# A four-layer graph network on one core: 30 dense tiles and 19 gathered in pairs, in a program without loops, with the strips in opposite order in every second layer

**Profile.** The page is one execution under the profiler, slowest core; times in us unless marked ns, Lnnn a source line. Parts: engine busy times, 40 slices in busy tenths (PEclk is TensorE's granted clock), DMA queues, the critical chain, the costliest instruction groups (busy, mean ns, idle before and its releaser), DMA issues. The chain is left out here.

```text
span 2260.4 us, 62263 instructions
## 1 busy us (share of the span) xinstructions
PE 2014.2 (89%) x22544; PEld 1809.7 (80%) x22544; DVE 1101.2 (49%) x3400; ACT 550.6 (24%) x1138; POOL 1289.4 (57%) x1579
## 2 busy tenths in 40 slices
PE   1005999999999988999999999999999999999998
PEld 1003888888888877999999989999999989999997
DVE  6885676767677742333333323333333334444444
ACT  3123555455445520111111101111111111111111
POOL 3303354546454516766666647766666377666663
PEclk8555999999999989999999999999999999999999
DMA  3514556465546466666666656666666566666664
GB/s 128 178 65 112 186 168 209 154 212 163 201 163 215 159 224 222 226 218 214 214 214 214 204 205 228 221 215 215 216 216 214 201 228 240 229 226 227 230 225 133
DMA packets 141027, 448.13 MB, mean 198 GB/s; under 512 B 34896, under 2 KB 91344, under 8 KB 131904
## 3 DMA queue, kind: packets, MB, share of 16 engines
q1 hardware_dynamic: 81232, 283.70, 32.6%
q0 software_dynamic: 59632, 162.22, 25.1%
HBM read 350.56 MB, written 95.25 MB: 197 GB/s over the span
## 5 line engine op out<-in xcount | busy, mean ns | idle before, releaser
L1197 POOL DMA_INDIRECT f_msg<-h_dram,f_idx x1216 | 1164.1, 957 | 336.2 <-issue 304.1
L1104 PE MATMUL f_ps_agg<-f_a,hp 128*128 128x256 f16 (+1 forms) x8232 | 1064.1, 272 | 4.5 <-ACT f_sums L1146 3.2
L1104 PEld LDWEIGHTS f_ps_agg<-f_a,hp 128*128 128x128 f16 x8232 | 739.7, 98 | 76.6 <-issue 5.2
L1104 PE MATMUL f_ps_build<-f_a,hp 128*128 128x256 f16 (+1 forms) x5096 | 602.6, 269 | 0.0
L1104 PEld LDWEIGHTS f_ps_build<-f_a,hp 128*128 128x128 f16 x5096 | 453.6, 98 | 44.0
L1069 PE MATMUL f_ps_gather<-f_hot_dst,f_msg 128*128 128x64 f16 (+1 forms) x4864 | 350.2, 195 | 21.4 <-DMA f_msg<-h_dram,f_idx 10.9
L1259 DVE SCALAR_TENSOR_TENSOR f_y<-f_ps_proj,f_c_sum,vec 128x256 f32<-128x256 f32 x196 | 94.5, 482 | 534.3 <-PE f_ps_proj L1053 533.7
L1135 ACT ACTIVATE f_a<-f_ps_build 128x392 f16<-128x392 f32 x544 | 268.9, 497 | 315.3 <-PE f_ps_build L1022 302.3
L1069 PEld LDWEIGHTS f_ps_gather<-f_hot_dst,f_msg 128*128 128x128 f16 x4864 | 303.3, 98 | 44.5 <-issue 14.1
L1194 POOL TENSOR_TENSOR f_pace<-f_pace 128x1 f32<-128x1 f32 x256 | 58.3, 228 | 352.9 <-PE f_ps_gather L1069 348.1
L1022 PE MATMUL f_ps_build<-f_hot_key,f_hot_lo 128*128 128x196 f16 x1088 | 228.7, 259 | 33.9 <-DVE f_hot_lo L1230 30.9
(11 more groups left out here) (129 smaller groups left out, 1014.7 us busy)
## 6 DMA issues: line engine op xcount, KB each, us to landing
f_a<-f_a_dram SPq DMA_DIRECT2D x51, 3136.0 KB
f_a_dram<-f_a SPq DMA_DIRECT2D x17, 3136.0 KB, 11.3
f_msg<-h_dram,f_idx POOLq DMA_INDIRECT x1216
h_dram<-hp SPq DMA_DIRECT2D x147, 128.0 KB
hp<-in_x_dram SPq DMA_DIRECT2D x7, 896.0 KB, 5.4
h_dram<-hp SPq DMA_DIRECT2D x7, 896.0 KB
f_res<-in_x_dram SPq DMA_DIRECT2D x49, 128.0 KB
f_x_dram<-f_res SPq DMA_DIRECT2D x49, 128.0 KB
```

The source lines that it names most:

```text
L1104: last = nc.tensor.matmul(self.ps_sums(strip)[:, k, 0:width], self.hp[:, layer % 2, h, part, k * P:(k + 1) * P], self.a_sb[:, b, h, 0:widt ...
L1197: pool.indirect_dma_start(out=self.msg[:, j, :], out_offset=None, in_=self.h_dram[strip.layer], in_offset=bass.IndirectOffsetOnAxis(ap=sel ...
```

**Old kernel.**

| engine | busy us | share |
|---|---|---|
| TensorE matmul | 2014.2 | 89% |
| TensorE weight load | 1809.7 | 80% |
| VectorE | 1101.2 | 49% |
| ScalarE | 550.6 | 24% |
| GpSimd | 1289.4 | 57% |

**Computes.**

```python
x = x + agg0(relu(layernorm(x) * gamma + beta))          # layer 0
x = layernorm(x)
h = relu(sage(x, W1)); h = relu(sage(h, W2)); h = sage(h, W3)   # layers 1 to 3
return layernorm(x + h)

def sage(x, src, dst, Wl, bl, Wr, n):                    # layer 0 has the same form
    msg = x[src]
    agg = segment_sum(msg, dst, num_segments=n)
    mean = agg / maximum(deg, 1.0)[:, None]
    return mean @ Wl.T + bl + x @ Wr.T
```

**Change tried.**

- 30 tiles are dense (15 full strips) and 19 are gathered. The gathered ones form nine units of two tiles with 36 chunks each and one unit of one tile with 17: 341 chunks a layer instead of 304. Every chunk adds to 64 destinations.
- The loops over strips are unrolled: the whole program is straight, ordered by a plan in steps of one source tile, and chunks follow at a fixed pace of steps (2.05 in layers 1 to 3) through a ring of 20 buffers. GpSimd has a wait ahead of each gather.
- Odd layers go through the strips from the last to the first, so that the two strips still in SBUF aren't loaded again: 39 strip loads instead of 51, 15 stores instead of 17.
- The strip and unit sums have two PSUM buffers each, and the copy `f_sums` goes. VectorE builds the destination matrices of four chunks in one instruction.
- In the first strip of each layer the source tiles are taken in the order in which they were finished. The edges of a chunk are found by one more indirect step in the setup.

```diff
-DT = 2 * NT // 3 + 1
-NS = -(-DT * P // SW)
+DT = 30
+NS = DT * P // SW
-CH = 19
-SETS = ((0, 5), (5, 10), (10, 15), (15, CH))
+UNIT_TILES = [(i, i + 1) for i in range(DT, NT - 1, 2)] + [(NT - 1,)]
+UNIT_CHUNKS = [36] * (len(UNIT_TILES) - 1) + [17]
+NU = len(UNIT_TILES)
+CH = sum(UNIT_CHUNKS)
+CW = 64
...
+LAYER_STEPS = NS * STRIP_STEPS
+SLOT_FIRST, SLOT_APART = 5, 12
+CLOSING = (4, 10, 16)
+CLOSING_NORM = (5, 15, 25)
+GATHER_FROM = (6, 30, 30, 30)
+GATHER_PACE = (2.0, 2.05, 2.05, 2.05)
+TURN_LEAD, ROOT_LEAD, Y_LAG, SQRT_LAG, RES_LEAD = 8, 5, 3, 8, 16
+HOT_LEAD = 8
+MSG = 20
+HD = 4
...
+def chunk_step(layer, c):
+    return layer * LAYER_STEPS + GATHER_FROM[layer] + int(c * GATHER_PACE[layer])
+def strip_of(q):
+    layer, i = divmod(q, NS)
+    return NS - 1 - i if layer % 2 else i
...
-    body(Strip(layer, 0, 0))
-    body(Strip(layer, 0, 1))
-    with eng.Fori(0, (NS - 3) // 2) as k:
-        body(Strip(layer, k + 1, 0))
-        body(Strip(layer, k + 1, 1))
-    body(Strip(layer, (NS - 1) // 2, 0))
...
         for g in range(SG):
+            count(0, g)
+        for step in range(LAST_STEP):
+            q, h = divmod(step, STRIP_STEPS)
+            layer, s = divmod(q, NS)
+            if job_at(step + TURN_LEAD):
+                turn(job_at(step + TURN_LEAD))
+            if job_at(step):
+                project(job_at(step))
+            for at_layer, c in CHUNKS_AT[step]:
+                add_chunk(at_layer, c)
+            if layer < LAYERS:
+                aggregate(q, h, tile_order(layer, s)[h])
+            if q < NS - 1:
+                for g in groups_at(h):
+                    count(q + 1, g)
...
-            for r, (start, end) in enumerate(SETS):
-                pool.wait_ge(self.paced, tiles * len(SETS) + r + 1)
-                wait(pool, self.chunk_done, (tiles - 1) * CH + end)
-                nc.gpsimd.tensor_tensor(self.pace[:, 0:1], self.pace[:, 1:2], self.pace[:, 1:2],
-                                        ALU.add).then_inc(self.paced, 1)
-                for j in range(start, end):
-                    pool.indirect_dma_start(
-                        out=self.msg[:, j, :], out_offset=None, in_=self.h_dram[strip.layer],
-                        in_offset=bass.IndirectOffsetOnAxis(ap=self.idx[:, b, j:j + 1].bitcast(U32), axis=0)
-                    ).then_inc(self.msg_in[j], 16)
...
         for layer in range(LAYERS):
             pool.wait_ge(self.h_out, 16 * (NT // PT + NT * layer))
+            for c in range(CH):
+                m = layer * CH + c
+                wait(pool, self.chunk_done, m - MSG + 1)
+                pool.indirect_dma_start(
+                    out=self.msg[:, m % MSG, :], out_offset=None, in_=self.h_dram[layer],
+                    in_offset=bass.IndirectOffsetOnAxis(ap=sh.chunk_src[:, c:c + 1].bitcast(U32), axis=0)
+                ).then_inc(self.msg_in[m % MSG], 16)
```

More of the change, by code:

```diff
@@ L408, in _ @@
                 ).then_inc(rows_in, 16)
-            for c in range(CC):
-                pool.indirect_dma_start(
-                    out=chunk[:, c, :], out_offset=None, in_=edges.rearrange("(n e) t -> n (e t)", e=P),
-                    in_offset=bass.IndirectOffsetOnAxis(ap=row_i[:, GC + c:GC + c + 1].bitcast(U32), axis=0)
-                ).then_inc(chunks_in, 16)
             pool.wait_ge(starts_ready, 1)
-            for c in range(GC):
+            for c in list(range(GC, GC + CC)) + list(range(GC)):
                 pool.indirect_dma_start(
@@ L440, in _ @@
         def _(pe):
[L441 removed]
+            pe.wait_ge(made, 6)
             feat.sum_rows(pe, ps_t[6:8])
@@ new lines, with __init__, norm, m @@
+RES = 4
+COUNTS_END = NT - 3
+SUMS_LO_LAG = 2
+HOT_LEAD = 8
+MSG = 20
+HD = 4
+NHB = -(-CH // HB)
+class Job:
+    def __init__(self, project_at, layer, tile, half, strip, unit):
+        self.project_at, self.layer, self.tile, self.half = project_at, layer, tile, half
+        self.strip, self.unit = strip, unit
+        self.n = None
+    @property
+    def norm(self):
+        return self.layer in NORM_LAYERS
+    @property
+    def m(self):
+        return NORM_LAYERS[self.layer] * NT + self.n - self.layer * NT
@@ new lines, in chunk_step, with loads_before, plan_jobs @@
+def chunk_step(layer, c):
[3 more added lines that the diff above has]
+    return NS - 1 - i if layer % 2 else i
+def loads_before(q):
+    layer, i = divmod(q, NS)
+    return (layer - 1) * len(range(2 + i % 2, NS, 2)) + i // 2
+def plan_jobs():
+    jobs = []
+    for layer in range(LAYERS):
+        end = (layer + 1) * LAYER_STEPS
+        closing = CLOSING_NORM if layer in NORM_LAYERS else CLOSING
+        slots = []
+        for s in range(NS):
+            after = layer * LAYER_STEPS + (s + 1) * STRIP_STEPS
+            for u in range(2):
+                lag = closing[u] if s == NS - 1 else SLOT_FIRST + u * SLOT_APART
+                jobs.append(Job(after + lag, layer, 2 * strip_of(layer * NS + s) + u, u, layer * NS + s, None))
+            if s < NS - 1:
+                slots += [after + SLOT_FIRST + u * SLOT_APART for u in (2, 3)]
+        slots.append(end + closing[2])
+        for p, tiles in enumerate(UNIT_TILES):
+            ready = chunk_step(layer, UNIT_FIRST[p] + UNIT_CHUNKS[p] - 1) + 6
+            for u, tile in enumerate(tiles):
+                slots = [t for t in slots if t >= ready]
+                jobs.append(Job(slots.pop(0), layer, tile, u, None, layer * NU + p))
+    jobs.sort(key=lambda job: job.project_at)
+    for n, job in enumerate(jobs):
+        job.n = n
+    return jobs
@@ new lines, with job_at, chunks_at @@
+JOBS = plan_jobs()
+LAST_STEP = JOBS[-1].project_at + 20
+FINISHED = {(job.layer, job.tile): job.n + 1 for job in JOBS}
+UNIT_DONE = {job.unit: job.n + 1 for job in JOBS if job.unit is not None}
+STRIP_DONE = {job.strip: job.n + 1 for job in JOBS if job.strip is not None}
+JOBS_AT = {job.project_at: job for job in JOBS}
+assert len(JOBS_AT) == LAYERS * NT and all(job.layer == job.n // NT for job in JOBS)
+def job_at(step):
+    return JOBS_AT.get(step)
+def chunks_at(step):
+    layer = step // LAYER_STEPS
+    return [(layer, c) for c in range(CH) if chunk_step(layer, c) == step] if layer < LAYERS else []
@@ L902, in groups_at @@
+CHUNKS_AT = [chunks_at(step) for step in range(LAST_STEP)]
+UNIT_ENDS = {chunk_step(layer, UNIT_FIRST[p] + UNIT_CHUNKS[p] - 1): layer * NU + p
+             for layer in range(LAYERS) for p in range(NU)}
+BATCHES_AT = {}
+for layer in range(LAYERS):
+    for b in range(NHB):
+        BATCHES_AT.setdefault(max(chunk_step(layer, b * HB) - HOT_LEAD, 0), []).append((layer, b))
+assert all(chunk_step(layer, CH - 1) < (layer + 1) * LAYER_STEPS for layer in range(LAYERS))
 def groups_at(h):
     return range(min(SG, SG * h // COUNTS_END), min(SG, SG * (h + 1) // COUNTS_END))
-TURN_AT, ROOT_AT, PROJECT_AT, Y_AT, SQRT_AT, APART = 0, 4, 7, 11, 17, 12
@@ L909, with tile_order @@
[L909 to L917, removed]
+def tile_order(layer, s):
+    if layer and s == 0:
+        return sorted(range(NT), key=lambda tile: FINISHED[layer - 1, tile])
+    return list(range(NT))
 class Fast:
@@ L978, in __init__ @@
         self.agg_done = sem("f_agg_done")
[L979 to L982, removed]
+        self.msg_in = [sem(f"f_msg_in{i}") for i in range(MSG)]
         self.dst_hot = sem("f_dst_hot")
@@ L994, in __init__ @@
         self.y_done = sem("f_y_done")
-        self.res_in = [sem(f"f_res_in{b}") for b in range(3)]
+        self.res_in = [sem(f"f_res_in{b}") for b in range(RES)]
         self.res_done = sem("f_res_done")
@@ L1001, in __init__, with count @@
         self.z_done = sem("f_z_done")
-        self.z_out = [sem(f"f_z_out{b}") for b in range(3)]
+        self.z_out = [sem(f"f_z_out{b}") for b in range(RES)]
         self.hi_done = sem("f_hi_done")
         self.piece_done = sem("f_piece_done")
-    def ps_sums(self, strip):
-        return self.ps_build if strip.layer and strip.slot else self.ps_agg
     def tensor(self, pe):
         nc, sh = self.nc, self.sh
-        def count(strip, g):
-            n = strip.s * SG + g
-            r = ring(g)
+        def count(s, g):
+            n = s * SG + g
+            batch = n // HB
@@ L1024, in count, with turn @@
                              start=True, stop=True).then_inc(self.counted, 1)
-        def turn(strip, u):
-            i = strip.tile(u)
+        def turn(job):
+            wait(pe, self.root_out, job.n)
             for k in range(KH):
                 for part in range(2):
-                    last = nc.tensor.matmul(self.ps_root[:, part, k, :],
-                                            self.hp[:, strip.layer % 2, i, part, k * P:(k + 1) * P],
+                    done = nc.tensor.matmul(self.ps_root[:, part, k, :],
+                                            self.hp[:, job.layer % 2, job.tile, part, k * P:(k + 1) * P],
@@ L1033, in turn @@
                                             sh.ident16[:], start=True, stop=True)
```

(168 more changed lines are left out.)

413 lines of the change are left out of this document (115 added, 298 removed).

**Outcome.** Change in run time: -6.2%.

The changed kernel takes 2121.03 us (median of 4 runs, 2118.4 to 2122.36) against 2260.48 us before in the same runs: a ratio of 0.938, 95% interval 0.937 to 0.940. That is 139 us less. The forecast was 2142 us, range 2105 to 2185. The profiled execution has a span of 2118.9 us.

What follows compares the result with a forecast made beforehand. TensorE was taken to bound the kernel from about 215 us on, with GpSimd becoming the limit in layers 1 to 3. Sum: 2261 - 66 (layer 0) - 15 (layer 1) - 38 (layers 2 and 3) = 2142 us, range 2105 to 2185.

Steps and rivals of the forecast that it cites:

- That TensorE bounds the kernel, and that a full strip costs 20.8 us of it: From about 215 us on; 16.5 strips to 15 saves 31 us a layer, 37 more chunks return about 6 us.
- That GpSimd becomes the limit in layers 1 to 3: 341 gathers at 1.26 us take 430 us, so layers 2 and 3 take 450 us, TensorE needing only about 444.
- 14 us ahead of the first gather and 6 us behind the last: Layers 2 and 3: about 14 us until the previous rows are stored, about 6 us to land and use the last chunk.
- That the saved strip loads gain nothing, because nobody waited for them: Strip reloads, called halved: less traffic on the DMA engines, but no time gained.
- That layer 1 is longer than layers 2 and 3, because layer 0's last tiles are normalised first: Start of layer 1: about 460 us for it, against 450 us for layers 2 and 3.
- Layer 0 from 617 to 550 us: Layer 0, from 215 us: without the loop 14 strips of about 37 us and one of 30, 66 us less.
- The strongest way to end slower, a longer issue of each gather through the wait ahead of it: GpSimd, layers 1 to 3: at 1.55 us an issue, 549 us each, about 2430 us whole; break-even near 1.37; slower 0.05.

**Why the prediction was right, and which of its terms were off.**

**The main cause.** The kernel went from 2260.5 to 2121.0 us, and the largest part of that, about half or somewhat more, comes from the new split: TensorE has fewer strips of 256 destinations to multiply, 15 full ones a layer instead of 16.5, for 37 more chunks of 128 gathered edges. The changed program with 34 dense tiles (17 strips) took 2222.4 us, with 32 tiles 2155.1, and with 30 tiles 2121.0: four dense tiles less are worth 101 us. The kernel before has 33, and no run has 33 in the new program. Half a strip costs 10.4 us and 35 chunks about 5.4 us (at an estimated 0.155 us each), so one dense tile more is worth 5.0 us in each of four layers, 20 us, and the split accounts for about 81 of the 139 us. Taken as half of the measured 67 us from 34 to 32 tiles, that one tile is worth 34 us, and the split accounts for about 68. Both are estimates. The rest, 58 to 71 us, belongs to the schedule, and it lies in layer 0: with 34 dense tiles layer 0 ended at 773.6 us instead of 832.3, while layers 1 to 3 took 475.6 to 476.9 us, against 469.5 to 475.4 before. The straight program is 23 us of it, if it is worth the same in both schedules: the kernel before, with its loop over strips unrolled and nothing else changed, took 2236.0 us. No run takes the other 35 to 48 us apart.

**That TensorE bounds the kernel, and that a full strip costs 20.8 us of it: right, until GpSimd becomes the limit.** Between 34 and 32 dense tiles a layer fell by 13.6 to 14.5 us, where 20.8 us less 36 chunks of 0.155 us gives 15.2. With 32 tiles TensorE was busy for 380.00 of 380 us in the middle of layer 1.

**That GpSimd becomes the limit in layers 1 to 3: right, and the main reason that these layers gained only 11 to 18 us each.** GpSimd issues a gather every 1.25 us, or 1.26 on average; the 341 of layer 1 kept it busy for 428 us without a pause (430 forecast). With every second gather left out, and TensorE's work and all strip loads as they were, layers 1 to 3 fell from 458 us each to 437.8, 441.1 and 437.5, and the kernel to 2062.7 us. So what the gathers can't deliver in time costs the changed kernel 58 us, about 20 a layer. That run halves the gathers' traffic too; that it is the issue and not the traffic which holds the layer up shows in GpSimd's 428 us without a pause, which stayed when the strip loads of 3.1 MB were left out. The step from 34 to 32 dense tiles saved 14 us in each of these layers, the same step from 32 to 30 only 4. Not all of the 20 us is the rate, though. A layer with 32 tiles took about 461.3 us with GpSimd pausing for 30 us of it; less the 15.2 us that one strip costs more than its chunks that is 446 us for 30 tiles, so the rate of issue costs about 12 us a layer (an estimate from these numbers). By the same estimate the other 8 lie at the start of the layer, where the first gathers come late and the clock falls: the mean granted clock over the first 60 us of layers 1 to 3 was 0.91 to 0.94, and 0.97 to 1.00 with half the gathers.

**14 us ahead of the first gather and 6 us behind the last: the second size was off.** Ahead it was 15.3 to 17.3 us. Behind the last gather's issue the layer ran on for 14.0 to 14.7 us. A gather that TensorE waits for takes about 11 us from issue to landing beside the 3.1 MB load of a strip, and about 4.3 us when those loads are left out. Without them that tail was 10.1 to 10.6 us and the kernel took 2107.3 us, 14 less. That is why layers 2 and 3 took 458 and 459 us and not 450. The Trainium skill, "DMA: Bandwidth & Descriptors", section "SWDGE vs HWDGE vs iDMA", says that transfers issued from GpSimd and from SyncE feed different internal queues of each DMA engine, and that the engine takes turns between them. The slower landing beside a load (11 us against 4.3) agrees with that.

**That the saved strip loads gain nothing, because nobody waited for them: right for the loads saved, but the loads that stay are not free.** With the same order of strips in every layer, so with 45 loads instead of 39, the kernel took 2124.2 us: the six loads are worth at most a few us. (The forecast called the loads halved; they fell from 51 to 39.) In the changed kernel the 39 loads cost 14 us, because the gathers have no lead: TensorE asks for a chunk every 2.05 of a layer's 735 steps, every 1.22 us if the layer takes 437.5 us as it does with half the gathers, faster than GpSimd's 1.26, so the ring of 20 buffers never gets ahead. With half the gathers the same loads left only 6.2 us of waits for gathered rows.

**That layer 1 is longer than layers 2 and 3, because layer 0's last tiles are normalised first: wrong.** It took 457.8 us, like them (457.7 and 458.8). Its first gather came 15.6 us after its start, in line with 15.3 and 17.3 for the others.

**Layer 0 from 617 to 550 us: the gain was right in kind and too small.** It fell by 104 us instead of 66. The forecast counted 14 strips of 37 us and a last one of 30. Thirteen of them took 35.5 us on average, which is 20 us less in all. The first ended at 241.7 us, so 27 us behind the 215 us from which the forecast counts, 10 less than it was given; it had ended at 239.9 us in the kernel before too. The last took 26.1 us, 4 less. The remaining 3 us are rounding.

The 37 us came from strips that ran at 36 and 39.5 us in turn, and they were full of waits: 16.8 us at the loop's jumps and 10.1 us for VectorE's key matrices, with a mean granted clock of 0.97 to 0.98 from 400 to 800 us. With the loop unrolled the old strips took 35 us; the new ones take 35.5 us though each has about 24 chunks in place of 19, and TensorE waits 0.8 us for the key matrices in the whole stage.

In the kernel before, the last strip took 32.95 us though it is half as wide, and TensorE sat idle for 10.1 us in it. VectorE, which makes the next destination matrices in the same stream, waited 15.1 us for one load of residual rows (`f_res`), issued between 800 and 803 us, right behind a store and a load of 3.1 MB each, issued at 799.0 and 799.6 us. The DMA engines were 100% busy in the first 10 us of that wait. From the kernel before, TensorE's wait in this strip (us in total, times, longest) and the VectorE instruction that held it up:

```profile
PE f_ps_gather L1069 <- DVE f_hot_dst L1239: 10.1, 1, 10.1
```

```profile
819.90 0.42 DVE L1272 TENSOR_TENSOR f_y<-f_y,f_res 128x256 f32<-128x256 f32 x1 [15.13 <-DMA f_res<-in_x_dram]
```

The forecast did not see this stall; the kernel before with its loop unrolled still has it. In the changed kernel the last strip takes 26.1 us at full width; it has no gathered chunks in it, as the last of the layer are added in the strip before.

**The strongest way to end slower, a longer issue of each gather through the wait ahead of it, did not happen.** The pitch from one gather to the next is 1.25 us with the wait, as it was without.

The sum was off by 21 us of 139 or so. Layer 0 came out 37 us better than forecast, layers 2 and 3 were 16 us worse, and layer 1 and the end cancelled each other.

**What to carry to other kernels.**

When work is moved from one engine to another, count the receiving engine's own rate over the whole stage, with the time at both ends in which it may not work: here 428 us for 341 gathers and 29 us of ends made 458 us, where TensorE alone would have needed about 446 (an estimate from the layers with 32 dense tiles). A buffer ring gives no cover when the consumer's pace is set a little faster than the producer's. A stage gains less from the next step of a split once the other engine has no pause left: here 14 us a layer from 34 to 32 dense tiles and 4 from 32 to 30. And a price taken from a stage that has stalls in it holds those stalls: look for the waits in it first, and for a stage's first and last pieces, which can differ from the rest.

**What the runs showed of the hardware.**

An indirect gather of 128 rows of 1 KB mostly took GpSimd 0.95 us, and the next began 0.30 us later, whether it had a semaphore wait ahead of it or not, in a loop or in straight code. The Trainium skill, "DMA: Bandwidth & Descriptors", section "Anatomy of one DMA — SWDGE (gpsimd) path", calls descriptor generation "small, variable" beside a fixed cost of about 2 us that is mostly waiting for the write. That is the price of one transfer. For gathers one behind another, the traces show another limit: with landings of up to 12 us it was the 1.25 us from one issue to the next that set the rate in layers 1 to 3 of the changed kernel.

The jump of the loop left TensorE idle for 2.6 to 3.2 us in layer 0, and cost nothing that shows in layers 1 to 3, where strips took 28.39 us with the loop and without. No run here tells why.

Straight code cost nothing that could be seen: 50610 instructions without a loop brought no wait put down to issue on TensorE in the steady strips of layer 0.
